# Gated alignment and mixture-of-experts block: w2 loaded late, small loads and a send by ScalarE, shared square roots, fewer filler matmuls

## What was changed

- SyncE loads w2 (1.15 MB) behind its own sends of the distances, with a semaphore of its own. Before, it loaded w2 and eight small tensors ahead of them.
- ScalarE issues the eight small loads, between its first instructions on the contexts.
- ScalarE takes the roots of batches 1 and 2 together: 12 instructions in place of 16.
- ScalarE issues the last of the eight sends; GpSimd issues three in place of four.
- ScalarE squares w2 for its norm after the table load and a copy, not before.
- Three groups of filler matmuls are gone: those near the end of the walk (9 calls), behind the transposes of `VD` (5 calls), and ahead of the gate's rows (2 calls).

```diff
+        ROOTS = [(0,), (1, 2), (3,)]
         def send(eng, b, side, done):
-            eng.wait_ge(dst_r, QB * b + QB)
+            eng.wait_ge(dst_r, QB * (1 + ROOTS.index(next(pair for pair in ROOTS if b in pair))))
 ...
 # SyncE
-            sync.dma_start(w2f[:, E, :], sW2).then_inc(w_in, 16)
-            sync.dma_start(w2f[:, 0:E, :], rW2.rearrange("e h d -> h e d")).then_inc(w_in, 16)
-            sync.dma_start(b1row[0:E, :], rb1).then_inc(w_in, 16)
-            ...
             sync.wait_ge(dall_init, 2)
             for b in range(B // 2):
                 for side in range(2):
                     send(sync, b, side, dall[0])
+            sync.dma_start(w2f[:, E, :], sW2).then_inc(w2_in, 16)
+            sync.dma_start(w2f[:, 0:E, :], rW2.rearrange("e h d -> h e d")).then_inc(w2_in, 16)
 # GpSimd
-            for b in range(B // 2, B):
-                for side in range(2):
-                    send(pool, b, side, dall[1])
+            for b, side in ((2, 0), (2, 1), (3, 0)):
+                send(pool, b, side, dall[1])
 # ScalarE
-            def roots(b):
-                act.wait_ge(d2_r, 2 * b + 2)
+            def roots(batches):
+                act.wait_ge(d2_r, 2 * batches[-1] + 2)
+                group = slice(batches[0], batches[-1] + 1)
                 for q in range(QB):
                     rows = slice(W * q, W * q + W)
-                    nc.scalar.activation(Dst[rows, b, :, LAG * q:LAG * q + HS],
+                    nc.scalar.activation(Dst[rows, group, :, LAG * q:LAG * q + HS],
 ...
+            def small_loads(b):
+                if b == 0:
+                    act.dma_start(b1row[0:E, :], rb1).then_inc(w_in, 16)
+                    ...
             for b in range(B):
+                small_loads(b)
                 context_norms(b)
                 evacuate_c(b)
 ...
-            for b in range(B):
-                roots(b)
+            for batches in ROOTS:
+                roots(batches)
+            act.wait_ge(dall_init, 2)
+            send(act, 3, 1, dall[2])
             squares_total()
-            weight_squares(0, w2flat[:, HALVES[0]], 0, 2)()
-            weight_squares(1, w2flat[:, HALVES[1]], 1, 2)()
             nc.scalar.preload_act_table_set("silu_and_others")
 ...
             nc.scalar.copy(far_iota, iotaL[:, :]).then_inc(far_r, 1)
+            weight_squares(0, w2flat[:, HALVES[0]], 0, 2)()
+            weight_squares(1, w2flat[:, HALVES[1]], 1, 2)()
 # TensorE
-            for i in range(HS - 8, HS - 2, 2):
-                pe.wait_ge(walk, i)
-                raise_clock(3, bank[4][:, 0:P])
 ...
             mm.then_inc(vT, 1)
-            raise_clock(5, bank[4][:, 0:P])
 ...
-            pe.wait_ge(rB_r, 2)
-            raise_clock(2)
```

More of the change, by code:

```diff
@@ L215, in build_kernel @@
         c_in = [sem(f"c_in{b}") for b in range(B)]
-        dall, skew, nhalf_r, xnT2_r = [sem("dall0"), sem("dall1")], sem("skew"), sem("nhalf_r"), sem("xnT2_r")
+        dall, skew, nhalf_r, xnT2_r = [sem("dall0"), sem("dall1"), sem("dall2")], sem("skew"), sem("nhalf_r"), sem("xnT2_r")
         w_in = sem("w_in")
@@ L227, in build_kernel @@
             sem(n) for n in ("csum_r", "csum_ps", "prep_T", "rwF_r", "wsum_r", "wscale_r", "own_r", "norms", "b_part", "b_in", "prep_c"))
-        w1_in, w1sq_r, xsq_r, cen_r, cens_r, xc_r, id_r, gt_r, vs_r, gvs_r, rwl_r = (sem(n) for n in (
-            "w1_in", "w1sq_r", "xsq_r", "cen_r", "cens_r", "xc_r", "id_r", "gt_r", "vs_r", "gvs_r", "rwl_r"))
+        w1_in, w2_in, w1sq_r, xsq_r, cen_r, cens_r, xc_r, id_r, gt_r, vs_r, gvs_r, rwl_r = (sem(n) for n in (
+            "w1_in", "w2_in", "w1sq_r", "xsq_r", "cen_r", "cens_r", "xc_r", "id_r", "gt_r", "vs_r", "gvs_r", "rwl_r"))
         fill_ps, fill_r, ct_r, cth_r, w2s_r, w2h_r, ctl_r, w2l_r, high_r, rest_ps, rest_r, copy_r, sub_r, ro_ps, ro_x, ro_hi, ro_lo, rB_ps, rB_r, pre_r = (sem(n) for n in (
@@ L347, in _ @@
             sync.wait_ge(o_out, 16 * (B // 2))
-        W_LOADS = 10
+        W_LOADS = 8
         B_LOADS = 9
@@ L522, in reversed_norms @@
                 nc.scalar.copy(bb[:, 1, :], pBB).then_inc(bbr_r, 1)
-            def roots(b):
-                act.wait_ge(d2_r, 2 * b + 2)
+            def roots(batches):
+                act.wait_ge(d2_r, 2 * batches[-1] + 2)
+                group = slice(batches[0], batches[-1] + 1)
                 for q in range(QB):
                     rows = slice(W * q, W * q + W)
-                    nc.scalar.activation(Dst[rows, b, :, LAG * q:LAG * q + HS],
-                                         d2[rows, b, :].rearrange("p (a i) -> p a i", a=2), ACT.Sqrt,
+                    nc.scalar.activation(Dst[rows, group, :, LAG * q:LAG * q + HS],
+                                         d2[rows, group, :].rearrange("p b (a i) -> p b a i", a=2), ACT.Sqrt,
                                          scale=-2.0).then_inc(dst_r, 1)
@@ L535, in piece @@
                         act.wait_ge(ready0, 8)
-                        act.wait_ge(w_in, 16 * W_LOADS)
+                        act.wait_ge(w2_in, 16 * 2)
                     else:
@@ L577, in leave_rest @@
                 nc.scalar.copy(item_half(n, 1), item_bank(n)).then_inc(rest_r, 1)
+            def small_loads(b):
+                if b == 0:
+                    act.dma_start(b1row[0:E, :], rb1).then_inc(w_in, 16)
+                    act.dma_start(b1row[E:NE, :], sb1.rearrange("(a h) -> a h", a=1)).then_inc(w_in, 16)
+                    act.dma_start(b2[0:E, :], rb2).then_inc(w_in, 16)
+                elif b == 1:
+                    act.dma_start(b2[E:NE, :], sb2.rearrange("(a h) -> a h", a=1)).then_inc(w_in, 16)
+                    act.dma_start(rw[:, :], routing_W).then_inc(w_in, 16)
+                elif b == 2:
+                    act.dma_start(ebias[:, :], expert_bias.rearrange("(a e) -> a e", a=1).to_broadcast([P, E])).then_inc(w_in, 16)
+                    act.dma_start(gates[:, 0:1], g_xattn.rearrange("(a e) -> a e", a=1).to_broadcast([P, 1])).then_inc(w_in, 16)
+                else:
+                    act.dma_start(gates[:, 1:2], g_ffn.rearrange("(a e) -> a e", a=1).to_broadcast([P, 1])).then_inc(w_in, 16)
             for b in range(B):
+                small_loads(b)
                 context_norms(b)
@@ L1266, in _ @@
                     dve.wait_ge(dall[0], 16 * B)
-                    dve.wait_ge(dall[1], 16 * B)
+                    dve.wait_ge(dall[1], 16 * (B - 1))
+                    dve.wait_ge(dall[2], 16)
                 else:
```

## What the kernel has to compute

```python
def _align_one(small, large):            # per batch: 128 x 256 each
    D = _pairwise_euclidean(small, large)
    R = _dtw_cost(D)                     # R[i,j] = D[i,j] + min(up, left, diagonal)
    i_idx, j_idx, valid = _backtrack(R, T_small, T_large)   # walk back from the last corner
    return zeros.at[j_idx].add(small[i_idx] * valid)

x = x + tanh(g_xattn[0]) * vmap(_align_one)(ctx_1024, _layernorm(x))
h = _layernorm(x)
shared = silu(h @ sW1 + sb1) @ sW2 + sb2
activation = sqrt(softplus(h @ routing_W.T + expert_bias))
combine = ...                            # the two largest of 8 experts, with their activations
routed = sum over e of combine[:, e] * (silu(h @ rW1[e] + rb1[e]) @ rW2[e] + rb2[e])
x = x + tanh(g_ffn[0]) * (shared + routed)
```

## The kernel as it stood

| What | Value |
|---|---|
| time, median of 3 runs | 136.17 us (135.95 to 136.47) |
| the profiled execution: its own time | 137.19 us |
| its span (slowest of 8 cores; 131.1 to 135.4) | 135.4 us |
| PE busy | 99.8 us (74%) |
| DVE busy | 106.3 us (79%) |
| ACT busy | 93.3 us (69%) |
| POOL busy | 64.1 us (47%) |
| chain that ended last | DVE 33%, PE 23%, ACT 20%, DMA 10%, POOL 7%, issue 4% |
| DMA | 4.45 MB, nearly all in the first 17 us |

### Profiler output for the unedited kernel

One profiled execution on the slowest core, in us unless ns is written; L12 is line 12 of the kernel. 1 busy time (PEld: TensorE's weight loads), 2 busy tenths in 40 slices (PEclk: granted clock), 3 DMA queues, 4 the chain that ended last, 5 costly groups with the idle time before them and its releaser, 6 DMA issues.

```text
span 135.4 us, 2897 instructions; the slowest of 8 cores (131.1 to 135.4 us)
## 1 busy us (share of the span) xinstructions
PE 99.8 (74%) x791; PEld 72.5 (54%) x791; DVE 106.3 (79%) x732; ACT 93.3 (69%) x237; POOL 64.1 (47%) x109
## 2 busy tenths in 40 slices
PE   3999501009995438569957999998589997999990
PEld 3889501009533325435736564354388995686770
DVE  5589693079988999999998999999977499887221
ACT  3454948339638999787777999996855594996500
POOL 7459787010583000000001999999990543394630
PEclk9999975555579975557997699999999999999998
DMA  4798725100000000000000000000000000000004
GB/s 105 194 254 206 257 23 53 19 0 2 0 2 0 0 2 0 0 2 5 0 0 7 0 2 0 0 0 9 2 5 0 0 5 0 0 5 0 0 0 155
DMA packets 6707, 4.45 MB, mean 33 GB/s; under 512 B 1578, under 2 KB 6660, under 8 KB 6692
## 3 DMA queue, kind: packets, MB, share of 16 engines
q1 hardware_dynamic: 6292, 4.00, 11.5%
q0 software_dynamic: 256, 0.15, 0.9%
q10 hardware_dynamic: 144, 0.13, 0.4%
HBM read 3.44 MB, written 0.52 MB: 29 GB/s over the span
## 4 chain that ended last, share of the span: by engine, by line
DVE 33%; PE 23%; ACT 20%; DMA 10%; POOL 7%; issue 4%; SPq 1%; DVEq 0%; ACTq 0%
PE bank L1063 8%; DMA Dall<-Dst 6%; ACT made L572 4%; DVE RL L1247 4%; DVE arena L1279 4%; DMA xt<-x 4%; PE bank L921 4%; DVE arena L1270 3%; ACT Dst L528 3%; DVE arena L1276 3%; PE bank L913 3%; DVE run_min L1255 3%; ACT xn L557 3%; DVE run_min L1233 2%; POOL made L407 2%
## 5 line engine op out<-in xcount | busy, mean ns | idle before, releaser
L1332 DVE SCALAR_TENSOR_TENSOR junk<-bank,VH,table 128x128 f32<-128x128 f32 x63 | 22.1, 351 | 2.4
L1270 DVE TENSOR_TENSOR arena<-arena 128x32 f32<-128x32 f32 x70 | 12.4, 177 | 6.6 <-DMA Dall<-Dst 6.6
L407 POOL TENSOR_TENSOR b2rest<-b,b2part 9x256 f32<-9x256 f32 x1 | 0.7, 658 | 32.0 <-ACT b2part L664 32.0
L1276 DVE TENSOR_TENSOR_SCAN arena<-arena,Dall 128x33 f32<-128x33 f32 x70 | 15.4, 220 | 0.0
L599 ACT ACTIVATE run_add<-LF 128x64 f16<-128x64 f16 x35 | 9.2, 262 | 8.0 <-DVE LF L1238 7.7
L407 POOL TENSOR_TENSOR Dall<-xnT,Dall 128x512 f16<-128x512 f32 x9 | 10.4, 1157 | 8.1 <-ACT Dall L791 6.7
L1063 PE MATMUL bank<-w,Dall 128*128 128x256 f16 x108 | 13.0, 273 | 0.1
L944 PE MATMUL bank<-RL,spreadM 128*128 128x128 f16 x64 | 10.7, 248 | 2.2 <-DVE RL L1247 2.1
L407 POOL TENSOR_TENSOR made<-xn,made 128x384 f16<-128x384 f32 x13 | 11.7, 908 | 0.2 <-ACT xn L557 0.2
L814 PE MATMUL bank<-ident,ones 128*128 128x128 f32 x56 | 9.9, 326 | 2.2 <-POOL ones L362 2.2
L1063 PEld LDWEIGHTS bank<-w,Dall 128*128 128x128 f16 x108 | 10.0, 98 | 2.6 <-issue 1.2
(11 more groups left out here) (293 smaller groups left out, 337.1 us busy)
## 6 DMA issues: line engine op xcount, KB each, us to landing
w1f<-L_ffn_rW SPq DMA_DIRECT2D x2, 512.0 KB, 7.7
w2f<-L_ffn_rW SPq DMA_DIRECT2D x1, 1024.0 KB
xt<-x SPq DMA_DIRECT2D x4, 128.0 KB, 4.2
out<-sq SPq DMA_DIRECT2D x2, 256.0 KB, 2.3
ct<-ctx SPq DMA_DIRECT2D x3, 128.0 KB, 4.8
Dall<-Dst SPq DMA_DIRECT2D x4, 35.0 KB
Dall<-Dst POOLq DMA_DIRECT2D x4, 35.0 KB, 5.1
ct<-ctx ACTq DMA_DIRECT2D x1, 128.0 KB, 3.4
```

The source lines that it names most:

```text
L407: return nc.gpsimd.tensor_tensor(o, whole, high, ALU.subtract)
L1270: nc.vector.tensor_tensor(M[:, t, 1:W + 1], R[:, t, 1:W + 1], R[:, t, 0:W], ALU.min).then_inc(mrow, 1)
L1276: nc.vector.tensor_tensor_scan(R[:, t + 1, :], M[:, t, :], Dall[:, :, t], BIG, ALU.min, ALU.add).then_inc(costs, 1)
L1332: nc.vector.scalar_tensor_tensor(out=junk[:, :], in0=far_iota, scalar=VH[:, i + 1:i + 2], in1=table[:, i, :], op0=ALU.is_le, op1=ALU.mult, ...
```

## Forecast, written ahead of the run

VectorE was taken to carry the kernel, waiting for the distances before its recurrence. Terms: -2.3 us at the start, -0.7 us for earlier transposes, +1.2 us for the clock, sum -1.8 us: 134.4 us, range 131.8 to 137.2 us.

## Measured

The kernel now needs 3.5% more time.

The changed kernel takes 141.17 us (median of 10 runs, 140.83 to 142.28), the kernel before 136.31 us in the same comparison: a ratio of 1.0354, with a 95% interval of 1.0311 to 1.0396. It is 4.9 us slower, outside the range of 131.8 to 137.2 us.

The account below looks back on a forecast made before the run.

Parts of the forecast that it names:

- VectorE carries the kernel: Whole kernel: VectorE busy from 27.95 us until near 99 us, so the change acts before that start and behind the walk.
- shared roots end 0.7 us earlier: Before the recurrence: four roots fewer than 16 instructions, 5.29 us, should end the roots some 0.7 us earlier, an estimate.
- GpSimd issues its last send 2.3 us sooner: Before the recurrence: with three sends in place of four, the last issue comes near 18.2 us, not 20.51 us.
- the last send lands as late after its issue as before: Before the recurrence: with the landing delay unchanged, the recurrence starts near 25.6 us: -2.3 us.
- may take some of it: Before the recurrence: w2's load, 1.15 MB, beside the sends may take some of the 2.3 us; no size given.
- the DMA engines were 13% busy from 24 to 28 us: Before the recurrence: the low DMA share was taken to show that the wait for the sends is delay, not bandwidth.
- The 7.4 us from the last issue to the start: Before the recurrence: the last of GpSimd's four sends, issued by 20.51 us, lands 7.4 us later.
- the transposes start 0.7 us earlier without fillers: Behind the walk: transposes began at 101.62 us, behind fillers, though the copy VD ended at 100.89 us: -0.7 us.
- the clock falls and costs 1.2 us: Behind the walk: idle TensorE's clock falls, returns within 3 to 4 us of dense work: +1.2 us after slack.
- The strongest way to a slower kernel: w2's packets hold the sends, start stays at 28 us, low clock costs 2.5 us: about 138.0 us; slower's chance 0.25.

## Looking back

### Why the prediction was wrong

The main cause is the place of w2's load. Put behind SyncE's sends it moves 1.15 MB at the same time as the last sends of the distances, for which the recurrence waits. With w2 beside them the last of GpSimd's sends took 8.2 to 9.5 us to land on the eight cores, and the DMA engines of core 0 had a busy share of over 1.0 from 20 to 24 us; with nothing changed but that the load was held back until the sends had landed, it took 4.7 to 5.6 us, and the kernel went from 139.71 to 135.89 us (ratios to the kernel before, each measured on the same chip: 1.0243 and 0.9917). Both of these kernels leave out ScalarE's wait for w2 (it squares w1 in its place); that wait is the second part: in the change as it stands, ScalarE waits until 28.1 us for w2 and squares it inside the recurrence. With those squares taken of w1 instead, the mean recurrence fell from 42.0 to 40.5 us and the ratio from 1.0354 to 1.0243. Together the two parts are more than the whole loss. That the kernel then beats the one before is no gain of the other changes by themselves: with the load late, SyncE's sends no longer stand behind it either, and with w2 loaded ahead of them again the start was at 26.3 to 26.5 us, no earlier than before.

Point by point:

- That VectorE carries the kernel, and that the change acts before the recurrence and behind the walk, was right for two places and left out a third. Start, recurrence and end hold 4.0 us of the 4.9 us that the kernel lost (means over the cores: +1.5, +1.2; median +1.3), and the 1.2 us of the recurrence were in no term. The other 0.9 us was not taken apart: the time is that of the slowest core, these are means and medians.
- That shared roots end 0.7 us earlier was right: on core 0 they took 4.56 us in place of 5.29, on the slowest core 4.98. (In this trace they also began 0.3 us earlier.) That GpSimd issues its last send 2.3 us sooner was a wrong sum: 0.7 us and one send of 0.75 us (a quarter of the 2.99 us for four) are 1.45 us. Its issues ended at 19.03 us on core 0, where they had ended at 20.62 us, 1.6 us sooner.
- That the last send lands as late after its issue as before, so that the start moves by -2.3 us, is the step that failed. The sentence behind it, that w2 "may take some of it", had the mechanism, but the sum put its price at nothing. On the mean of the cores the last landing came 5.1 us after GpSimd's last issue before, and 8.3 us after the change. The start moved by +1.5 us, 3.8 us off. The price could be estimated from the page before: 1.15 MB at the 250 GB/s that the loads reached are 4.6 us, and they fall between the issue of the sends and their landing; holding the load back moved the start by 3.7 us (28.1 to 24.4 us). The argument that the DMA engines were 13% busy from 24 to 28 us was read from the kernel before, in which w2 had long landed.
- The 7.4 us from the last issue to the start also came from one core, the slowest, which started at 27.95 us; core 0 needed 4.2 us, and seven of eight had their first scan at 25.1 to 26.2 us. The slowest core's delay was taken for the kernel's.
- Not in the sum at all: ScalarE squares w2 in front of its first step of the recurrence. On core 0 the squares began at 28.14 us and that step at 30.59 us, and VectorE waited 1.10 us for a later one at 37 us.
- That the transposes start 0.7 us earlier without fillers (matmuls whose result nobody reads) was right: 0.73 us behind VD before, 0.15 us after.
- That the clock falls and costs 1.2 us had the mechanism right and the size too small. From 104 to 108 us TensorE ran at 0.50, not 1.00, with 40 instructions in place of 66. The end took 34.7 us and not 33.4; with the 0.6 us gained, the clock cost about 1.9 us. Alone, taking the fillers out of the kernel before cost 0.7% (137.82 us, ratio 1.0069, interval 1.0021 to 1.0118).
- The strongest way to a slower kernel, about 138.0 us, named both causes; it priced neither the recurrence nor a start later than before.

The Trainium skill, page "DMA: Bandwidth & Descriptors", section "Issuing engines are not separate DMA queues", says that DMAs of the scalar, sync and gpsimd engines "will ultimately run on the same 16 DMA engines and interleave with each other". The traces agree: sends issued by GpSimd went from 8.9 to 4.8 us (median on core 0) when SyncE's load was moved away.

Without fillers the rows of core 0 show a clock of 0.50 from 104 to 108 us, behind a stretch (100 to 104 us) in which TensorE was busy for 1.83 of 4 us, and 1.00 where fillers made that 3.77 us. The Trainium skill, page "TensorE: Matmul & The Clock Gate", section "Part 1: The HAM clock gate", describes a clock that runs at 1.2 GHz unless activity releases it to 2.4 GHz; these rows agree.

With w2 ahead of the sends and the fillers back, what is left of the change (small loads and a send on ScalarE, shared roots) took 136.97 us, ratio 1.0027 (0.9983 to 1.0072), no difference. With w2 out of the sends' way and its squares not waited for, the kernel without fillers was at 0.9917 (0.9880 to 0.9954), and the lack of fillers costs 0.7% in the kernel before. A kernel with the held-back load and the fillers, and with the true squares of w2 at a later place, was not run.

### What to carry to other kernels

A load that is moved "late" has to be placed against the transfers that run then, not only against its own reader: price its bytes at the rate that the profile shows and see whose landing falls inside. Ask also which instruction reads the late data, and what stands behind it on the same engine. And read a delay on several cores before it carries a sum: the slowest core may owe its place to that very delay.

### What the runs showed of the hardware

Small sends and a bulk load hold each other up. With SyncE's load of 1.15 MB held back, the last of GpSimd's three sends of 35 KB landed 4.7 to 5.6 us after its issue on the eight cores, and beside the load 8.2 to 9.5 us; the load's 1 MB part went from 5.6 to 10.4 us on core 0 as well. So the sends, which were wanted first, paid for the load, which was wanted much later.

A full DMA share is not a full rate. Beside the sends the windows of core 0 show shares of 1.06 to 1.18 with 95 to 224 GB/s; the load by itself, from 26 to 28 us, shows 1.00 with 313 GB/s.

Fillers behind the walk cost 0.6 us and save more. Without them the transposes came 0.6 us sooner, but from there to the end took 32.9 us in place of 31.0 (median core) after the change, and 32.8 us where the fillers alone were taken out of the kernel before; it was longer on every core.
